# Weights cast once into bf16 mirrors in device memory, and read back through the hardware queues

### What is the reference?

```python
xn = layernorm(x)                         # x: (4, 2048, 2048), f32
# retention layer
q, k, v = split(xn @ w_qkv)               # w_qkv 2048 x 6144; 16 heads of 128
y = ((xpos(q) @ xpos(k).T) * decay_mask) @ v
s = (silu(xn @ w_g) * groupnorm(y)) @ w_proj
# transformer layer (h = layernorm(xn)), causal attention over 16 heads
x2 = xn + attention(h @ wq.T, h @ wk.T, h @ wv.T) @ wo.T
out2 = x2 + gelu(layernorm(x2) @ w_ff1.T) @ w_ff2.T    # w_ff1 8192 x 2048
# per position one of three: xn + bias, xn + low-rank(xn), out2
g = silu(where(d == 0, out0, where(d == 1, out1, out2)))
return x + s * g
```

### What was edited?

Six bf16 mirrors in device memory are added, for `w_g`, `w_proj`, the attention weights, `wo`, `ff1` and `ff2`. GpSimd's queue fills them with casting DMAs from device memory to device memory, in 30 portions: one after each of the 24 tiles of phase 0, and one for each head of the retention stage from then on, after the load of the next head's weights. In a mirror, each 128-column block is laid out as its tile is in SBUF, one contiguous row per partition. The later stages read the mirrors without a cast. Their loads are issued from SyncE's queue, and those of stage B from ScalarE's queue, with one DMA of 2 MB in place of four parts. The retention weights are loaded as before.

```diff
+        mirv = lambda m: m.rearrange("(k p) (c j) -> k p c j", p=P, j=P)
+        castv = lambda w: w.rearrange("(c p) (k j) -> k p c j", p=P, j=P)
...
+            def _mkcast(stream, dst4, src4, k0, k1, key):
+                def go():
+                    def _(g):
+                        for k in range(k0, k1):
+                            self.dma(g, stream, dst4[k], src4[k])
+                    self.G(_)
+                    if key is not None:
+                        self.pc[key] = self.tok(self.dsem(stream))
+                return go
+
+            def _fill(stream, mir4, srcv, key, nch):
+                K = mir4.shape[0]
+                nch = min(nch, K)
+                bounds = [K * i // nch for i in range(nch + 1)]
+                for i in range(nch):
+                    self.pump.append(_mkcast(stream, mir4, srcv,
+                                             bounds[i], bounds[i + 1],
+                                             key if i == nch - 1 else None))
+            _fill("pc0", self.wgbf_s, castv(w_g), "wg", 2)
+            _fill("pc0", self.wprojbf_s, castv(w_proj), "wproj", 2)
+            _fill("pc0", self.woTbf_s, castv(woT), "wo", 2)
+            _fill("pc1", self.wqkvTfbf_s, castv(wqkvT_f), "qkvTf", 8)
+            _fill("pc1", self.ff1Tbf_s, castv(ff1T), "ff1", 10)
+            _fill("pc1", self.ff2Tbf_s, castv(ff2T), "ff2", 6)
...
                 e = tp_tile(xn_tok[idx % 2], t_r, xn_allT, T, idx * P)
                 buf_guard[idx % 2] = [e]
+                self.pump_step()
...
                 buf_guard[idx % 2] = [e1, e2]
+                self.pump_step()
...
             if h + 1 < H:
                 self.load_head(h + 1, kind)
+            if kind == "ret":
+                self.pump_step()
...
-            def _(g, ft=ft, buf=buf):
-                self.wt(g, *self.g_w[buf])
-                self.dma(g, f"wh{buf}", self.wq_h[buf].ap(),
-                         self.ff1T_r[:, :, ft * P:(ft + 1) * P])
-            self.G(_)
-            wl = self.tok(self.dsem(f"wh{buf}"))
+            def _(s, ft=ft, buf=buf):
+                self.wt(s, *self.g_w[buf], self.pc["ff1"])
+                self.dma(s, f"whh{buf}", self.wq_h[buf].ap(),
+                         self.ff1Tbf_s[ft])
+            self.Y(_)
+            wl = self.tok(self.dsem(f"whh{buf}"))
...
-                def _(g, ct2=ct2, buf=buf):
-                    self.wt(g, *g_wff2[buf], *self.mem_guard)
-                    qf = FT // 4 if FT % 4 == 0 else FT
-                    for qi in range(0, FT, max(1, qf)):
-                        qn = min(max(1, qf), FT - qi)
-                        wl_q.append(self.dma(
-                            g, f"wf2{buf}", wff2[buf][:, qi:qi + qn, :],
-                            self.ff2T_r[:, qi:qi + qn, ct2 * P:(ct2 + 1) * P]))
-                self.G(_)
+                def _(sc, ct2=ct2, buf=buf):
+                    self.wt(sc, *g_wff2[buf], *self.mem_guard, self.pc["ff2"])
+                    wl_q.append(self.dma(sc, f"wf2h{buf}", wff2[buf][:, :, :],
+                                         self.ff2Tbf_s[ct2]))
+                self.S(_)
```

More of the change, by code:

```diff
@@ L134, in dma, with pump_step, pump_drain @@
         return self.tok(sem)
+    def pump_step(self, n=1):
+        for _ in range(n):
+            if self.pump:
+                self.pump.pop(0)()
+    def pump_drain(self):
+        while self.pump:
+            self.pump.pop(0)()
     def T(self, fn): fn(self.nc.tensor)
@@ L177, in build @@
         hg_sp = dint("hg_sp", [F, OWN])
+        wg_bf = dint("wg_bf", [C, C])
+        wproj_bf = dint("wproj_bf", [C, C])
+        wqkvTf_bf = dint("wqkvTf_bf", [3 * C, C])
+        woT_bf = dint("woT_bf", [C, C])
+        ff1T_bf = dint("ff1T_bf", [F, C])
+        ff2T_bf = dint("ff2T_bf", [C, F])
         r3 = lambda ap: ap.rearrange("(a p) n -> p a n", p=P)
@@ L186, in build @@
         self.ff2T_r = r3(ff2T)
+        mirv = lambda m: m.rearrange("(k p) (c j) -> k p c j", p=P, j=P)
+        castv = lambda w: w.rearrange("(c p) (k j) -> k p c j", p=P, j=P)
+        self.wgbf_s = mirv(wg_bf)
+        self.wprojbf_s = mirv(wproj_bf)
+        self.wqkvTfbf_s = mirv(wqkvTf_bf)
+        self.woTbf_s = mirv(woT_bf)
+        self.ff1Tbf_s = mirv(ff1T_bf)
+        self.ff2Tbf_s = mirv(ff2T_bf)
         wdT_r = r3(w_downT)
@@ L267, in _emit_all @@
             self.consts_sq, self.consts_sg, self.consts_sp = consts_sq, consts_sg, consts_sp
+            self.pc = {}
+            self.pump = []
+            def _mkcast(stream, dst4, src4, k0, k1, key):
[21 more added lines that the diff above has]
+            _fill("pc1", self.ff2Tbf_s, castv(ff2T), "ff2", 6)
             def _(v):
@@ L485, in _emit_all @@
             ret_end = (self.tok(s_t), self.tok(s_v), self.tok(s_s))
+            self.pump_drain()
             self.tab_es.close()
@@ L632, in load_head, with _ @@
         buf = h % 2
-        wsrc = self.wqkv_r if kind == "ret" else self.wqkvTf_r
         C = cfg.C
-        def _(g, h=h, buf=buf):
-            self.wt(g, *self.g_w[buf], *self.g_w2[buf], *self.mem_guard)
-            self.dma(g, f"wh{buf}", self.wq_h[buf].ap(),
[L639 to L643, removed]
-        self.G(_)
-        wtok = self.tok(self.dsem(f"wh{buf}"))
+        H = cfg.H
+        if kind == "ret":
+            wsrc = self.wqkv_r
+            def _(g, h=h, buf=buf):
+                self.wt(g, *self.g_w[buf], *self.g_w2[buf], *self.mem_guard)
+                self.dma(g, f"wh{buf}", self.wq_h[buf].ap(),
+                         wsrc[:, :, 0 * C + h * P:0 * C + (h + 1) * P])
+                self.dma(g, f"wh{buf}", self.wk_h[buf].ap(),
+                         wsrc[:, :, 1 * C + h * P:1 * C + (h + 1) * P])
+                self.dma(g, f"wh{buf}", self.wv_h[buf].ap(),
+                         wsrc[:, :, 2 * C + h * P:2 * C + (h + 1) * P])
+            self.G(_)
+            wtok = self.tok(self.dsem(f"wh{buf}"))
+        else:
+            def _(s, h=h, buf=buf):
+                self.wt(s, *self.g_w[buf], *self.g_w2[buf], *self.mem_guard,
+                        self.pc["qkvTf"])
+                self.dma(s, f"whh{buf}", self.wq_h[buf].ap(),
+                         self.wqkvTfbf_s[0 * H + h])
+                self.dma(s, f"whh{buf}", self.wk_h[buf].ap(),
+                         self.wqkvTfbf_s[1 * H + h])
+                self.dma(s, f"whh{buf}", self.wv_h[buf].ap(),
+                         self.wqkvTfbf_s[2 * H + h])
+            self.Y(_)
+            wtok = self.tok(self.dsem(f"whh{buf}"))
         ttok = None
@@ L1192, in emit_gate_proj, with _ @@
             buf = dct % 2
[L1194 to L1197, removed]
-            self.G(_)
-            wload[dct] = self.tok(self.dsem(f"wh{buf}"))
+            def _(s, dct=dct, buf=buf):
+                self.wt(s, *self.g_w[buf], *self.mem_guard, self.pc["wg"])
+                self.dma(s, f"whh{buf}", self.wq_h[buf].ap(),
+                         self.wgbf_s[dct])
+            self.Y(_)
+            wload[dct] = self.tok(self.dsem(f"whh{buf}"))
             yld_box = []
@@ L1254, in emit_gate_proj, with _ @@
             buf = ct2 % 2
-            def _(g, ct2=ct2, buf=buf):
[L1257 to L1261, removed]
+            def _(s, ct2=ct2, buf=buf):
+                self.wt(s, *self.g_w2[buf], self.pc["wproj"])
+                self.dma(s, f"wkh{buf}", self.wk_h[buf].ap(),
+                         self.wprojbf_s[ct2])
+            self.Y(_)
+            wl = self.tok(self.dsem(f"wkh{buf}"))
             for ci, (c0, cw) in enumerate(cfg.own_chunks):
@@ L1467, in emit_wo_x2_ln2, with _ @@
             buf = ct2 % 2
-            def _(g, ct2=ct2, buf=buf):
-                self.wt(g, *self.g_w[buf])
-                self.dma(g, f"wh{buf}", self.wq_h[buf].ap(),
-                         self.woT_r[:, :, ct2 * P:(ct2 + 1) * P])
-            self.G(_)
-            wl = self.tok(self.dsem(f"wh{buf}"))
+            def _(s, ct2=ct2, buf=buf):
+                self.wt(s, *self.g_w[buf], self.pc["wo"])
+                self.dma(s, f"whh{buf}", self.wq_h[buf].ap(),
+                         self.woTbf_s[ct2])
+            self.Y(_)
+            wl = self.tok(self.dsem(f"whh{buf}"))
             for ci, (c0, cw) in enumerate(cfg.own_chunks):
@@ L1771, in _ @@
                       hg_ld=hg_ld, hg3=hg3):
-                    qf = FT // 4 if FT % 4 == 0 else FT
-                    nq = (FT + max(1, qf) - 1) // max(1, qf)
-                    self.wt(t, hg_ld, *self.bfree[key])
+                    self.wt(t, hg_ld, *self.bfree[key], wl_q[0])
                     for ft in range(FT):
-                        if ft % max(1, qf) == 0:
-                            self.wt(t, wl_q[ft // max(1, qf)])
                         inst = t.matmul(pb[key][:, 0:cw], wff2[buf][:, ft, :],
```

### What did one profiled run look like?

The page is one execution under the profiler, slowest core; times in us unless marked ns, Lnnn a source line. Parts: engine busy times, 40 slices in busy tenths (PEclk is TensorE's granted clock), DMA queues, the critical chain, the costliest instruction groups (busy, mean ns, idle before and its releaser), DMA issues.

```text
span 6313.2 us, 63243 instructions; the slowest of 8 cores (6254.6 to 6313.2 us)
## 1 busy us (share of the span) xinstructions
PE 3887.3 (62%) x18156; PEld 1775.2 (28%) x18468; DVE 1638.1 (26%) x3980; ACT 902.6 (14%) x1869; POOL 421.0 (7%) x410
## 2 busy tenths in 40 slices
PE   1376666666665775565665655655648885663664
PEld 1223333333332222232322323323213332221222
DVE  6613333332333137312222222222040000111111
ACT  2101111111111221112222122122001110000000
POOL 0000000000000001000000000000001111111110
PEclk9898777788787777676776776776879998886887
DMA  3132232323221435011111211210437888888786
GB/s 109 54 40 33 33 37 29 37 29 44 28 38 19 51 46 70 8 16 12 21 15 12 24 12 12 24 12 8 75 60 91 97 95 128 88 87 161 74 85 105
DMA packets 764664, 319.21 MB, mean 51 GB/s; under 512 B 703648, under 2 KB 728480, under 8 KB 759232
## 3 DMA queue, kind: packets, MB, share of 16 engines
q0 software_dynamic: 704832, 201.61, 32.5%
q1 hardware_dynamic: 59520, 113.54, 5.3%
HBM read 474.76 MB, written 41.94 MB: 82 GB/s over the span
## 4 chain that ended last, share of the span: by engine, by line
PE 44%; DMA 19%; DVE 17%; issue 12%; ACT 6%; DVEq 1%; ACTq 0%; POOLq 0%; SPq 0%; POOL 0%; another core or an unknown queue 0%
DMA wff<-ff2T 12%; PE pbA L802 5%; PE pbB L802 4%; DMA wqh<-ff1T 4%; PE pbA L743 3%; PE pbB L743 3%; ACT scp L973 3%; PE pbA L684 2%; PE pbA L1630 2%; PE pbS L1050 2%; PE pbB L1630 2%; PE pbY L1050 2%; PE pbB L684 2%; DVE scT_sb L1031 2%; PE pbA L948 2%
## 5 line engine op out<-in xcount | busy, mean ns | idle before, releaser
L1778 PE MATMUL pbA<-xn_allT,wff 128*128 128x512 bf16 x1002 | 284.5, 445 | 219.6 <-DMA wff<-ff2T 140.7
L1778 PE MATMUL pbB<-xn_allT,wff 128*128 128x512 bf16 x1004 | 281.2, 440 | 136.6 <-DMA wff<-ff2T 134.5
L802 PE MATMUL pbA<-xn_allT,wvh 128*128 128x512 bf16 x978 | 296.7, 461 | 41.3 <-DVE vtok L828 14.3
L1630 PE MATMUL pbA<-bufA,wqh 128*128 128x512 bf16 x1003 | 236.9, 387 | 132.5 <-DVE bufA L1593 68.1
L802 PE MATMUL pbB<-xn_allT,wvh 128*128 128x512 bf16 x1023 | 260.7, 413 | 53.2 <-DVE vtok L828 40.8
L1050 PE MATMUL pbY<-vtok,scT_sb 128*128 128x128 bf16 x1024 | 117.9, 286 | 281.5 <-DVE scT_sb L1034 281.5
L1050 PE MATMUL pbS<-vtok,scT_sb 128*128 128x128 bf16 x1280 | 122.0, 259 | 236.5 <-DVE scT_sb L1034 236.5
L1019 PE MATMUL pbT<-eye_sb,scp 128*128 128x128 bf16 x2304 | 256.4, 283 | 3.2 <-DVE wtp L987 1.3
L828 DVE COPY vtok<-pbT 128x512 bf16<-128x512 bf16 x128 | 54.4, 425 | 732.5 <-PE pbT L820 732.5
L743 PE MATMUL pbA<-xn_allT,wkh 128*128 128x512 bf16 x1023 | 234.4, 382 | 1.2 <-PE pbD L714 0.3
L743 PE MATMUL pbB<-xn_allT,wkh 128*128 128x512 bf16 x993 | 230.2, 383 | 3.0 <-DVE kb_sb L759 1.3
(11 more groups left out here) (285 smaller groups left out, 5310.5 us busy)
## 6 DMA issues: line engine op xcount, KB each, us to landing
wff<-ff2T POOLq DMA_DIRECT2D x128, 512.0 KB, 8.0
wqh<-ff1T POOLq DMA_DIRECT2D x64, 512.0 KB, 7.9
p0x<-x_all SPq DMA_DIRECT2D x16, 1024.0 KB, 4.8
xn_allT<-hg_sp SPq DMA_DIRECT2D x2, 8192.0 KB, 37.1
p0x<-x_own SPq DMA_DIRECT2D x8, 1024.0 KB, 4.8
wqh<-w_qkv POOLq DMA_DIRECT2D x16, 512.0 KB, 6.8
wkh<-w_qkv POOLq DMA_DIRECT2D x16, 512.0 KB, 6.5
wvh<-w_qkv POOLq DMA_DIRECT2D x16, 512.0 KB, 7.4
```

The costliest lines, as they stand in the source:

```text
L802: inst = t.matmul(pb[key][:, 0:cw], self.wv_h[buf][:, ct, :], self.xn_allT[:, ct, c0:c0 + cw], start=(ct == 0), stop=(ct == CT - 1))
L1630: inst = t.matmul(pb[key][:, 0:cw], self.wq_h[buf][:, ct, :], self.bufA[:, ct, c0:c0 + cw], start=(ct == 0), stop=(ct == CT - 1))
L1778: inst = t.matmul(pb[key][:, 0:cw], wff2[buf][:, ft, :], hg3[:, ft, 0:cw], start=(ft == 0), stop=(ft == FT - 1))
```

### How long did it take before?

| | |
|---|---|
| Time, median of 2 (range) | 6497.0 us (6437.41 to 6556.59) |
| Profiled execution: its time / span of its slowest core | 6315.57 / 6313.2 us |
| Busy PE / DVE / ACT / POOL | 62% / 26% / 14% / 7% |
| Mean granted TensorE clock, core 0 | 0.790 |
| Chain that ended last, by engine | PE 44%, DMA 19%, DVE 17%, issue 12%, ACT 6% |
| Largest entries of it by line | DMA wff<-ff2T 12%, PE pbA L802 5%, PE pbB L802 4%, DMA wqh<-ff1T 4% |
| Software DMA queue (casting loads) | 704832 packets, 32.5% of the 16 engines' span |
| Hardware DMA queue | 59520 packets, 5.3% |
| PE busy in L1630 (stage A), pbA + pbB | 236.9 + 230.1 us, 64 passes |
| PE busy in L1778 (stage B), pbA + pbB | 284.5 + 281.2 us, 32 passes |

### What did the forecast say?

GpSimd's queue ahead of the first head and the order of the load-issuing queues decide: +850, +310, +110 and +160 give +1430 us on 6440, about 7850 us, range 7350 to 8700.

### What happened to the run time?

Run time went up by 23.2%.

The changed kernel took 7950.07 us in the median (7779.93 to 8142.78, 13 runs), the kernel before 6428.26 us (6330.03 to 6601.22, 10 runs). The ratio is 1.232, with a 95% interval of 1.2232 to 1.2407: clearly slower, as forecast. In some executions the cores of one die ran at a lower granted clock and took longer (0.713 against 0.740 in the profiled execution of the changed kernel), so ratios are taken from executions without this, and stages are compared on core 7, which lies on the other die: 6259.5 us before, 7784.9 us after.

A forecast was written before the change was run, and what follows sets the result against it.

The forecast's parts named there:

- 160 casts ahead of the first head: Phase 0, GpSimd's queue: 160 casting DMAs of 7.9 us each delay the first head's load to near 1264 us, +850 us.
- The worry that writes to device memory might be slower: Casts into the mirrors: if writes to device memory are slower than casting loads, the loss grows in proportion; no size given.
- Stage A, loads issued behind the store: Stage A: SyncE loads only after the pass's store; 7.3 us PE, about 1 gelu, about 3 load; about 13 us, +310.
- The clock's term: Stage A: some clock lost in the gap between passes, counted within about 13 us a pass; no size of its own.
- Projection and `wo`: Projection and `wo`: stores precede the loads in the same place as in stage A; 32 passes x 3.5 us, +110 us.
- Stage B, 33 us a pass: Stage B: ScalarE loads behind the silu; 5.2 us to its end, 9.6 load, 17.7 PE; 33 us against 28.0, +160 us.
- The sum: Whole kernel: losses add to +1430 us on 6440 us, the lower of the times before, giving about 7850 us.
- The strongest way to the other side: Casts of 2.5 us fit phase 0, loads run ahead, stage B takes 18 us a pass: about 6150 us; chance of faster 0.02.

### Why was the prediction right?

The forecast was 7850 us (7350 to 8700), slower by over 2% with a chance of 0.95; measured were 7950.07 us and a ratio of 1.232. The main cause is the place of the casts in GpSimd's queue: 160 of them stand ahead of the first retention head's weights, so its first matmul moved from 423 us to 1335, which is 912 of the 1525 us lost on core 7. With the same casts given out over later stages, and nothing else altered, it came at 446 us, and the ratio to the kernel before fell from 1.232 to 1.102. The second cause is that the new loads lost their lead; with each issued one pass earlier, and the casts left where they were, core 7 took 6720.0 us instead of 7784.9. With both mended the ratio was 0.922.

- **160 casts ahead of the first head, 7.9 us each, +850 us.** Right. They took 8.2 us each, and phase 0 grew by 912 us. That each waits for the landing of the one before was only a small part of it: with two in flight the first head of core 7 still started at 1157 us, each cast landing after 15.7 us instead of 8.0. The worry that writes to device memory might be slower than loads into SBUF was not borne out: `ff1`'s casts took 7.9 us in the median, as its casting loads did before.
- **Stage A, loads issued behind the store, 13 us a pass, +310 us.** Right in mechanism, too small in size: 912 / 64 = 14.2 us, +377. The mis-sized term is the wait between two passes: forecast were about 1 us for the gelu and 3 for the load, and PE was idle 5.3 us a pass. In one gap read from the trace, 1.4 us passed from PE's last matmul to the issue of the load (gelu 0.6, issue of the store 0.3, and the steps between them), the load took 3.6, and PE started 0.35 us after it had landed. The clock's term was about right: the forecast leaves 1.7 us a pass for it, and PE was busy 570 us instead of 464, which is 1.7 us in each of 64 passes. The granted clock of the stage fell from 0.98 to 0.83 of full speed, that is a mixture of 1.2 and 2.4 GHz; after the gap the first 16 matmuls took 4.99 us, and the 16 before it 3.62. With the loads issued one pass earlier the clock was 0.99 and the stage 448 us. The Trainium skill, page "TensorE: Matmul & The Clock Gate", section "HAM oscillation — how this bites in real kernels", describes this pattern: a wait for a DMA between bursts lets the clock fall, and each burst starts slow. The trace agrees: 4.99 against 3.62 us for 16 matmuls.
- **Projection and `wo`, 3.5 us a pass, +110 us.** Right in mechanism, too small: gate and projection +66, `wo` +102. The mis-sized part is `wo`: its 16 passes waited 94.0 us for their loads, 5.9 us a pass, and PE was busy 33 us longer. With the loads of the projection and of `wo` issued one pass earlier, the whole loss was gone (417 and 329 us, before 427 and 329).
- **Stage B, 33 us a pass, +160 us.** The sign was right, the size was not: +50 us. Two terms of the pass were too high. The load of 2 MB took 8.0 us, not the 9.6 taken over from the rate of the activations' load. And PE's 64 matmuls took 16.1 us a pass (514.3 us in the stage, before 566.4) and not 17.7; before, PE had waited several times a pass for quarters of the weights, and whether that is why was not tried. So a pass took 29.2 us in the mean instead of 33.
- **The sum.** 1430 us forecast, 1525 on core 7. Phase 0, stage A, and projection with `wo` were 62, 67 and 58 us too low, stage B 110 too high, and retention and attention (+24, -6) were left out. Part of the closeness is luck: these errors cancel in part, and the 6440 us that the sum starts from lie 110 us above the fastest execution of the kernel before (6330.03 us).
- **The strongest way to the other side** needed casts of 2.5 us and loads that run ahead. The first was far off (8.2 us). The second was sound as a mechanism: with loads ahead, a pass of stage B takes 14.24 us, and the stage 630 us instead of the 1025 before the change.

So the mirrors pay once their loads are issued one pass earlier: stage B then took 395 us less than before the change, and stage A 87 less. The new queues and the single 2 MB load belong to that gain; what each is worth was not tried apart. The change hid it under a queue filled in the wrong place and loads issued in the wrong place.

### What carries over to other kernels?

Before background work is put into an in-order queue, count what stands behind it there: here 160 casts of 8.2 us stood ahead of one load that everything waited for, while the same queue stood empty for the 1933 us of the softmax attention. When a load moves to another engine's queue, read which instruction now precedes it and what that one waits for; a double buffer without an early issue is no prefetch, and a load of 3.6 us that starts late costs more than one of 7.9 us that starts early. A stage that does not move although its DMA share falls from 83% to 29% has traded one wait for another.

### What did the runs show of the hardware?

- Casts from device memory to device memory, writing 256 B for each 512 B read, cost about as much as casting loads into SBUF: for `ff1` 7.9 us for 512 KB in both cases, and over all weights but `ff2` 6.5 to 8.6 us in the median on core 7, where the casting loads of the same weights before took 6.9 to 8.1. The Trainium skill, page "DMA: Bandwidth & Descriptors", section "Specifications", gives 512 B as the smallest transfer for line rate, with read-modify-write below it. No run here shows an added cost of writing such pieces to device memory in place of SBUF.
- GpSimd's casts and SyncE's loads slow each other: the load of a `w_proj` block from its mirror took 8.7 us beside casts, 3.7 us without, and the casts of `ff1` that ran in that stage 9.8 us, where they took 8.0 in phase 0. The Trainium skill, page "DMA: Bandwidth & Descriptors", section "Issuing engines are not separate DMA queues", says that the DMAs of all issuing engines run on the same 16 engines; the 8.7 us agree with that.
- A gap of about 5 us in each pass of 14.2 us lowered the granted clock of a whole stage to 0.83, and raised PE's busy time by 106 us over 64 passes (570 against 464); with the loads issued earlier and the gaps gone, the clock was 0.99 and PE was busy 446 us.
